# Moving half of a relu from ScalarE to VectorE in the unrolled frame steps of a graph-convolution and transformer kernel

### What does this kernel compute?

```python
def _layer(x, A, W, b, g, be, m, v, relu):
    x = jnp.einsum('btvc,co->btvo', x, W)
    x = jnp.einsum('uv,btvo->btuo', A, x)
    x = x + b
    x = (x - m) * (g * jax.lax.rsqrt(v + EPS)) + be
    if relu:
        x = jax.nn.relu(x)
    return x
x = _layer(x, A, W0, ..., relu=True)      # 3 -> 128 channels
x = _layer(x, A, W1, ..., relu=True)      # 128 -> 128
x = _layer(x, A, W2, ..., relu=False)     # 128 -> 64
h = x.mean(axis=2)
h = h + attn(layernorm(h))                # mamba-like mixer and MLP
h = h + ffn(layernorm(h))                 # attention and 8 experts, top 2
```

### What was edited?

In the unrolled steps ScalarE's instruction for the second bank of the first relu is removed, and VectorE issues its own form of it there, four steps ahead of its vertex sum, as it does in the loop.

```diff
             def tile(i, steps):          # ScalarE
                 for s in range(steps or STEPS):
                     if not steps or s + 2 < steps:
                         h1_relu(at + s + 2, s % 2)
-                        if steps and s + 2 >= 4:
-                            h1_relu_rest(at + s + 2, s % 2)
...
-            def h1_relu_rest(k, par):
-
-                act.wait_ge(h1_summed, 2 * k + 2)
-                act.activation(h1[:, par, BLOCKS // 2:, :].rearrange("v k c -> v (k c)"), h1_ps[:, 1, :],
-                               ACT.Relu).then_inc(h1_ready[1], 1)
...
             def tile(i, steps):          # VectorE
                 at = i * STEPS
                 for s in range(steps or STEPS):
-                    if not steps:
+                    if not steps or s + 4 < steps:
                         h1_relu(at + s + 4, s % 2)
```

### Where does the old version spend its time?

The page is one execution under the profiler, slowest core; times in us unless marked ns, Lnnn a source line. Parts: engine busy times, 40 slices in busy tenths (PEclk is TensorE's granted clock), DMA queues, the critical chain, the costliest instruction groups (busy, mean ns, idle before and its releaser), DMA issues.

```text
span 923.9 us, 18107 instructions
## 1 busy us (share of the span) xinstructions
PE 860.0 (93%) x6596; PEld 788.3 (85%) x6596; DVE 672.1 (73%) x1112; ACT 576.5 (62%) x940; POOL 350.4 (38%) x184
## 2 busy tenths in 40 slices
PE   5999999999999999999999999998999678689997
PEld 3899999999999999999999998898877355378996
DVE  4677777777777777777777777768485655667776
ACT  2566666666666666666666667787776444644332
POOL 2355555555555555555555554444344300000000
PEclk8999999999999999999999999999999779769999
DMA  4200100000000000000010000000000000000000
GB/s 146 84 8 21 21 13 7 21 21 12 9 21 21 13 7 21 21 13 7 21 21 11 9 21 19 12 14 15 7 12 1 1 1 1 1 1 1 7 6 12
DMA packets 25179, 15.72 MB, mean 17 GB/s; under 512 B 22210, under 2 KB 23860, under 8 KB 24890
## 3 DMA queue, kind: packets, MB, share of 16 engines
q1 hardware_dynamic: 25146, 15.29, 6.6%
HBM read 11.91 MB, written 3.38 MB: 17 GB/s over the span
## 4 chain that ended last, share of the span: by engine, by line
PE 78%; DVE 12%; ACT 4%; issue 3%; DMA 1%; DVEq 0%; POOL 0%; SPq 0%; ACTq 0%
PE ps L359 37%; PE ps L348 8%; PE ps L368 7%; PE ps L369 7%; PE ps L370 7%; PE ps L725 2%; PE ps L713 1%; DVE buf_r L1171 1%; DVE buf L1451 1%; DVE n_tok L1561 1%; PE ps L576 1%; PE ps L714 1%; PE ps L340 1%; DVE buf L1189 1%; PE ps L486 1%
## 5 line engine op out<-in xcount | busy, mean ns | idle before, releaser
L1052 POOL TENSOR_TENSOR buf<-buf,mean_a 128x900 f32<-128x900 f32 x170 | 331.8, 1952 | 377.5 <-ACT buf L802 370.0
L359 PE MATMUL ps<-gcn_sb,buf 113*128 113x150 f32 x2736 | 391.0, 295 | 7.6 <-DVE buf_r L1171 6.8
L359 PEld LDWEIGHTS ps<-gcn_sb,buf 113*128 113x128 f32 x2736 | 361.0, 190 | 9.6 <-DVE buf_r L1171 7.9
L1171 DVE TENSOR_TENSOR buf_r<-ps,buf_r 128x450 fp32r<-128x450 f32 x342 | 212.9, 626 | 94.6 <-ACT buf_r L786 94.4
L802 ACT ACTIVATE buf<-ps,c,bn_t 128x900 f32<-128x900 f32 x171 | 188.4, 1102 | 108.5 <-PE ps L370 108.2
L786 ACT ACTIVATE buf_r<-ps 128x450 fp32r<-128x450 f32 x342 | 187.0, 548 | 94.9 <-PE ps L359 94.7
L1189 DVE TENSOR_REDUCE buf<-buf 128x900 f32 (+1 forms) x171 | 184.7, 1080 | 2.5 <-POOL buf L1052 2.2
L1176 DVE TENSOR_SCALAR buf<-ps 113x512 f32<-113x512 f32 x140 | 96.6, 690 | 74.5 <-PE ps L348 74.5
L368 PE MATMUL ps<-buf_r,w1g_h 128*128 128x450 f32 x342 | 143.5, 420 | 1.3 <-ACT buf L802 1.3
L369 PE MATMUL ps<-buf_r,w1g_h 128*128 128x450 f32 x342 | 125.6, 367 | 0.0
L370 PE MATMUL ps<-buf_r,w1g_l 128*128 128x450 f32 x342 | 124.9, 365 | 0.0
(11 more groups left out here) (188 smaller groups left out, 628.1 us busy)
## 6 DMA issues: line engine op xcount, KB each, us to landing
gx_rows<-gx_parts SPq DMA_DIRECT2D x22, 126.6 KB, 3.7
buf_g<-gx_rows SPq DMA_DIRECT2D x43, 63.3 KB
moe_sb<-moe SPq DMA_DIRECT2D x1, 2064.0 KB, 10.6
x_tile<-x SPq DMA_DIRECT2D x22, 84.4 KB, 3.5
buf_g<-gx_rows SPq DMA_DIRECT2D x43, 42.2 KB
tail_sb<-tail SPq DMA_DIRECT2D x1, 1269.5 KB, 6.2
buf_g<-gx_rows SPq DMA_DIRECT2D x43, 21.1 KB
gcn_sb<-gcn SPq DMA_DIRECT2D x1, 586.0 KB, 4.2
```

The costliest lines, as they stand in the source:

```text
L359: mm = pe.matmul(g_ps[:, v, at:at + 2 * V], h1[:, par, b, :], g("mix", BR)[:, b % 2 * 2 * V:(b % 2 + 1) * 2 * V], start=(k == 0), stop=(k ...
L1052: pool.tensor_tensor(split(h2w[:, s % 2, :], SF), split(h2[:, s % 2, :], SF), mean_a[:].rearrange("p (a v) -> p a v", a=1).to_broadcast([P ...
L1171: dve.tensor_tensor(gl[:, par, cols], g_ps[:, v, :], gh[:, par, cols].bitcast(F32), ALU.subtract).then_inc(g_ready, 1)
```

### What were the times without the change?

| | |
|---|---|
| median of 3 runs | 925.79 us (924.95 to 926.86) |
| profiled execution, its own time | 925.78 us |
| span of the profile | 923.9 us |
| TensorE matmul busy | 860.0 us (93%) |
| VectorE busy | 672.1 us (73%) |
| ScalarE busy | 576.5 us (62%) |
| GpSimd busy | 350.4 us (38%) |

### What happened to the run time?

The edit cost 0.71% of the run time.

The changed kernel takes 932.22 us (median of 6 runs, 930.22 to 934.80), the kernel before 925.63 us (6 runs, 924.95 to 927.47). The ratio is 1.0071, with a 95% interval from 1.0051 to 1.0090: slower by about 6.6 us. The forecast was 929.0 us, so the direction held and the size was missed by half.

A forecast was written before the change was run, and what follows sets the result against it. The prediction took TensorE's matmuls, about 4 us a frame step, as setting the pace, held up mainly by VectorE; 4.8 us of longer waits less 1.6 us of ScalarE's relief gave +3.2 us, so 929.0 us, between 925.3 and 932.0.

The forecast's parts named there:

- ScalarE's relief: Unrolled steps: taking 31 relus of about 0.59 us from ScalarE lies mostly beside the path and gives back only 1.58 us.
- three places of ScalarE's second relu on the chain of waits: Places where that relu stands on the chain for 0.49, 0.49 and 0.60 us, with VectorE idle and able to do its half.
- seven waits grow by one relu each: TensorE's seven waits for the low part of g, 6.4 us in all, each grow by 0.69 us: 4.8 us.
- the sum ends there: Over the whole kernel, only the longer waits and ScalarE's relief were priced: 4.8 - 1.6 = +3.2 us.
- may begin to wait too: Some lighter steps, whose VectorE work now comes near the step's length, may begin to wait; named as a blur, without size.
- VectorE meets GpSimd's operations at another place: VectorE starting its tail work at another moment meets GpSimd's operations elsewhere; named as a blur, without size.
- The rival that the clock suggested: Raised after the measurement, without a chance: half clock in two 3.5 us stretches carries much loss; full clock returns 1.7 us each.

### Why the direction was right and the size wrong

The main cause of the slowdown is VectorE's relu in twelve of the 31 steps, those in and right behind the stretches in which VectorE also does heavy tail work and runs without a gap. There the added relus lengthen the chain that TensorE waits for. With the relu on VectorE in these twelve steps alone the kernel lost 7.1 us (932.40 against 925.26); with it on VectorE in the other nineteen alone it gained 0.8 us (924.43). The two together make 6.3 us, which agrees with the 6.6 us of the whole change within the intervals.

Point by point:

- **That ScalarE's relief is small: right, its size a little off.** The forecast counted three places of ScalarE's second relu on the chain of waits, 1.58 us. With that relu left out and nothing given to VectorE the kernel took 924.20 against 925.26 us, 1.1 us less (0.5 to 2.1 by the interval), and with only the nineteen lighter relus moved 0.8 us less. The traces of both show 0.8 us, and where it is missing: one of the three places, at 575.6 us, gave back nothing, since VectorE was not idle there, as the forecast had it, but in its vertex sum until 576.4 us. Average busy shares would have misled: over the unrolled stretch ScalarE was the busier of the two (120.8 us against 115.8 us of VectorE, of 164 us), and relieving it of 31 relus bought almost nothing.

- **That seven waits grow by one relu each, 4.8 us: right for six of them, and the sum is in part luck.** With VectorE taking the relu in just the seven steps ahead of TensorE's seven waits, the kernel lost 5.2 us (0.46% to 0.74%). In its trace the mixes of six of these steps begin 0.58 to 0.60 us later than before, each counted from the mix ahead of it, instead of the 0.69 us of the forecast, and that of the seventh 0.22 us. That is 3.8 us in all. Another 1.35 us arose in two steps whose relu had not moved: the one behind the second and the one behind the third heavy stretch, 0.70 and 0.65 us.

- **That the sum ends there: wrong, and this is the step that failed.** The forecast mentioned that lighter steps "may begin to wait too", but put no price on it. Steps right behind the seven joined the chain. With VectorE taking the relu in just the five steps of this kind the kernel took 925.65 against 925.44 us, so alone they cost nothing. They had slack, but only as long as VectorE came into them on time. Behind a step that the seven relus had delayed, their own relu adds to the delay: in the trace with all twelve moved, the two steps named above come 1.29 and 1.25 us later than before, 1.2 us more than with the seven; the other three add little. By the medians the twelve lost 7.1 us and the seven 5.2 us; of the 3.4 us by which the forecast fell short this difference of 1.9 us is the largest part, though it is taken from intervals that overlap. Not all of it need be the relus: in the profiled execution with the twelve one mix of the first heavy stretch ran at half clock, which made that stretch 1.1 us longer than with the seven. How often the other executions held such a fall was not measured.

- **That VectorE meets GpSimd's operations at another place: right, unpriced.** With the seven relus moved, one operation on 128x8 values that needs 0.17 us took 1.87 us, because it began 0.1 us after the start of a weighting by GpSimd of 1.94 us and ended with it. In the third heavy stretch the same operation took 1.80 us. In the kernel before, it took 0.17 us in both places. This agrees with the Trainium skill, "SBUF — State Buffer", section "Who interferes with whom": a VectorE operation with two inputs in SBUF and a GpSimd operation that reads SBUF exclude each other, and the one that starts second waits for the whole of the first. The two places lie in the two steps that came 0.70 and 0.65 us later though their relu had not moved; how much of that the meeting with GpSimd makes up was not separated.

- **The rival that the clock suggested does not carry the loss, but it is not nothing.** In the changed kernel TensorE ran at half clock twice, some 3.5 us each time, after short waits, and its busy time rose by 3.9 us (860.0 to 863.9 us). That looks like the missing part of the loss. With matmuls that nobody reads put into the two waits, the clock was at 1.00 in both places, and the kernel took 933.46 us, no less than the 932.22 us of the change itself. What the mixes no longer lost to the clock, TensorE waited for VectorE at the next mix instead (1.34 us). With the relu moved in the twelve heavy steps alone the clock was at 1.00 there without such matmuls, and these two stretches were no shorter either (22.47 and 22.62 us, against 21.90 and 22.63 us at half clock). Slow matmuls beneath another engine's chain cost nothing there. It also tells why TensorE's wait for VectorE rose by only 0.2 us in the changed kernel: part of the wait had turned into slow work. In the first heavy stretch, where TensorE's wait at the next mix is only 0.41 us at full clock, half clock did cost 1.1 us (27.78 us with it and 26.70 us without it, for the same relus moved).

The Trainium skill, "Perfetto Trace Analysis", section "Optimizing Scalar/DVE Operations", says that work which either engine can do may be moved to ScalarE when VectorE is saturated. The runs agree, with the word saturated read by step: before the change VectorE's share was 73% of the span, but it was busy for 9.5 to 9.8 of 10 us over 580 to 590, 630 to 640 and 670 to 680 us, in the three heavy stretches.

### What carries over to other kernels?

Where work can go to either of two engines, assign it step by step, by which of them runs without a gap there: here the nineteen light steps gained 0.8 us and the twelve heavy ones lost 7.1 us from the same edit. When pricing work added to an engine, don't stop at the waits that the old trace shows; go on into the steps behind each of them and subtract their slack from the delay that is carried in, for steps that cost nothing alone cost something behind a late one. And don't read an engine's busy time or its waits alone when the clock moves: waiting and slow work stand in for each other.

### What did the runs show of the hardware?

After the same pauses TensorE's granted clock fell to half in one execution and stayed up in another. In the changed kernel, over 629 to 631 us, TensorE worked for 0.63 of 2 us, between pauses of 0.50 and 1.34 us around one first layer, and then ran at 0.50 of full speed until about 635 us. With the relu moved in the twelve heavy steps alone, pauses of 0.50 and 1.34 us (632 to 634 us, again 0.63 of 2 us) left it at 1.00. In the first heavy stretch it was the other way round: after pauses of 0.28 and 1.34 us the clock fell to 0.50 in the kernel of the twelve (586 to 588 us) and stayed at 1.00 in the changed kernel (584 to 586 us). In the kernel before, waits of up to 1.43 us for VectorE left it at 1.00. What decides between the two is not shown by these runs.
